# A fused mixing and routed feed-forward kernel: loads, prologue and bias table in a new order, and tile 30's residual added by VectorE

## The edit

The loads are dealt out anew: A/router and W1 to ScalarE's queue, W2 and a b2 broadcast to all partitions to GpSimd's, so the sync queue has only cond and W0 ahead of W_base. The warming of TensorE (14 transposes in four places) becomes four matmuls of 32 columns at the start. The PE, ScalarE and VectorE orders of the prologue change with it: b2 is added by VectorE, W_base's first high part is made by ScalarE, the copy of the kernel matrices by VectorE, the bias rows come by a transpose of the bias columns, and Exp has no early table load. GpSimd copies the bias rows and builds its bias table before tile 5's remainder. VectorE adds the residual to tile 30's second half; TensorE adds it to tile 31's second half alone.

```diff
@@ -11,7 +11,7 @@
...
 
-WARM = {"start": 8, "condT": 2, "h1": 3, "h2": 1}
+WARM = 4
 
@@ -152,11 +152,11 @@
...
 
-        xT_bank = (U0 + 1, 1)
+        xT_bank = (U0 + 1, 3)
         def xT_ps_of(t):
...
 
-        w_banks = [banks[:, c] for c in range(OB)]
+        w_banks = [banks[:, b] for b in (0, 1, 2, 1)]
         arT = banks[:, R1, 0:DC * SM]
@@ -190,7 +190,7 @@
...
 
-        halves = ((26, 0), (27, 0), (26, 1), (27, 1), (28, 1), (28, 0), (29, 0), (29, 1), (30, 0), (31, 0))
+        halves = ((26, 0), (27, 0), (26, 1), (27, 1), (28, 1), (28, 0), (29, 0), (29, 1), (30, 0), (30, 1), (31, 0))
         HALVED = halves[0][0]
@@ -272,9 +273,6 @@
...
             sp.dma_start(W0_sb[:], W0).then_inc(ld_w0, 16)
-            sp.dma_start(W1_sb[:], W1).then_inc(ld_w1, 16)
-            sp.dma_start(ar_sb[0:R, :], A_w).then_inc(ld_ar, 16)
-            sp.dma_start(ar_sb[R:SM, :], router_w).then_inc(ld_ar, 16)
             load_wb(0)
@@ -307,15 +305,13 @@
...
                     sp.wait_ge(final_ok, t + 1)
-                elif t < LATE:
+                elif t < LAST:
                     sp.wait_ge(final_half_ok, max(half_no(t, 0), half_no(t, 1)))
...
                 else:
-                    if t == LATE:
-                        sp.wait_ge(final_act_ok, 1)
                     sp.dma_start(out_t[t], out_sb[:, t % OBUFS, :]).then_inc(stored[t % OBUFS], 16)
@@ -377,6 +373,8 @@
...
                                pattern=[[-1, P]], channel_multiplier=1).then_inc(ident_ok, 1)
+            pool.dma_start(W2_sb[:], W2).then_inc(ld_w2, 16)
+            pool.dma_start(b2_bc[:], b2.unsqueeze(0).to_broadcast([P, KC])).then_inc(ld_b2, 16)
             pool.dma_start(kwn[:], weight.rearrange("(c k) o i one -> (k o) c (i one)", c=KCH)).then_inc(ld_kw, 16)
@@ -418,8 +416,6 @@
...
             pool.wait_ge(al_ok, 2)
-            low_x(5)
-            pool.wait_ge(xT_lp_ok, 3)
             bias_rows_of(0)
@@ -427,6 +423,8 @@
...
             pool.wait_ge(sbias_p_ok, 1)
+            low_x(5)
+            pool.wait_ge(xT_lp_ok, 3)
             for p in range(2, PAIRS):
@@ -513,7 +511,7 @@
...
                 mix(t, 1, r1_bank(t))
-                if t >= LATE:
+                if t == LAST:
                     pe.wait_ge(ld_x[t % XBUFS], 16 * (t // XBUFS + 1))
@@ -550,7 +548,7 @@
...
                 for _ in range(n):
-                    pe.transpose(banks[:, U0, 0:P], ident[:], ident[:])
+                    pe.matmul(banks[:, U0, 0:CH], warm[:], warm[:, 0:CH], start=True, stop=True)
 
@@ -561,39 +559,34 @@
...
                 pe.wait_ge(ld_x[t], 16)
-                if t == 1:
-                    pe.wait_ge(wT_l_ok, 2)
                 for k in range(DC):
...
 
+            pe.wait_ge(warm_set, 1)
+            keep_busy(WARM)
             pe.wait_ge(ident_ok, 2)
-            keep_busy(WARM["start"])
             pe.wait_ge(ld_cond, 16)
             pe.transpose(pz[:, 0:P], cond_sb[:], ident[:]).then_inc(condT_ps, 1)
-            keep_busy(WARM["condT"])
-            pe.wait_ge(ld_w0, 16)
-            pe.wait_ge(condT_ok, 1)
-            pe.matmul(pz[:, P:2 * P], W0_sb[:], condT[:], start=True, stop=True).then_inc(h1_ps, 1)
-            keep_busy(WARM["h1"])
-            pe.wait_ge(ld_w1, 16)
-            pe.wait_ge(h1_ok, 1)
-            pe.matmul(pz[:, 0:P], W1_sb[:], h1T[:], start=True, stop=True).then_inc(h2_ps, 1)
-            keep_busy(WARM["h2"])
-            transposes_w(0)
-            transposes_w(1)
-            pe.wait_ge(ld_w2, 16)
-            pe.wait_ge(ld_b2, 16)
-            pe.wait_ge(ones_set, 1)
-            pe.wait_ge(h2_ok, 1)
-            pe.matmul(pz[:, P:P + KC], h2T[:], W2_sb[:], start=True, stop=False)
-            pe.matmul(pz[:, P:P + KC], ones_row[:], b2_row[:], start=False, stop=True).then_inc(clog_ps, 1)
             pe.wait_ge(ld_ar, 32)
...
             last.then_inc(arT_ps, 1)
+            pe.wait_ge(ld_w0, 16)
+            pe.wait_ge(condT_ok, 1)
+            pe.matmul(pz[:, P:2 * P], W0_sb[:], condT[:], start=True, stop=True).then_inc(h1_ps, 1)
+            transposes_w(0)
+            pe.wait_ge(wsum_a_ok, 1)
+            pe.wait_ge(ld_w1, 16)
+            pe.wait_ge(h1_ok, 1)
+            pe.matmul(wsum_bc, wsum_a[:].to_broadcast([SM, P]), ident[0:SM, 0:SM], start=True, stop=True)
+            pe.matmul(pz[:, 0:P], W1_sb[:], h1T[:], start=True, stop=True).then_inc(h2_ps, 1)
+            transposes_w(1)
+            pe.wait_ge(ld_w2, 16)
+            pe.wait_ge(h2_ok, 1)
+            pe.matmul(pz[:, P:P + KC], h2T[:], W2_sb[:], start=True, stop=True).then_inc(clog_ps, 1)
             transposes_x(0)
@@ -601,20 +594,15 @@
...
             transposes_x(1)
-            pe.wait_ge(cexp_ok, 1)
-            pe.wait_ge(wsum_a_ok, 1)
-            pe.matmul(wsum_bc, wsum_a[:].to_broadcast([SM, P]), ident[0:SM, 0:SM],
-                      start=True, stop=True).then_inc(wsum_bc_ps, 1)
             product(0, 0)
+            transposes_w(2)
             pe.wait_ge(sel_ok, 1)
...
                       start=True, stop=True).then_inc(attcol_ps_ok, 1)
-            transposes_w(2)
-            product(1, 0, 0, DC // 2)
             transposes_w(3)
-            product(1, 0, DC // 2, DC)
+            product(1, 0)
             pe.wait_ge(wsum_s_ok, 1)
@@ -622,10 +610,11 @@
...
             pe.wait_ge(kbblk_ok, 1)
-            pe.matmul(aggb_col_ps, kbblk[:].rearrange("p s o -> p (s o)"), attm[:], start=True, stop=True)
-            pe.matmul(aggb_row_ps, attm[:], kbblk[:].rearrange("p s o -> p (s o)"),
+            pe.matmul(aggb_col_ps, kbblk[:].rearrange("p s o -> p (s o)"), attm[:],
                       start=True, stop=True).then_inc(aggb_ps, 1)
             product(1, 1)
+            pe.wait_ge(aggb_col_ok, 1)
+            pe.transpose(aggb_row_ps, aggb_col[:], ident[:]).then_inc(aggb_row_ps_ok, 1)
             product(2, 0)
@@ -733,51 +722,49 @@
...
             def final_second(t):
-                act.wait_ge(tail_ps, t + 2 if t == LAST else t + 1)
+                act.wait_ge(tail_ps, t + 2)
                 act.wait_ge(stored[t % OBUFS], 16 * (t // OBUFS))
...
 
+            act.dma_start(ar_sb[0:R, :], A_w).then_inc(ld_ar, 16)
+            act.dma_start(ar_sb[R:SM, :], router_w).then_inc(ld_ar, 16)
             act.dma_start(b0_col[:], b0.unsqueeze(1)).then_inc(ld_b0, 16)
+            act.dma_start(W1_sb[:], W1).then_inc(ld_w1, 16)
             act.dma_start(b1_col[:], b1.unsqueeze(1)).then_inc(ld_b1, 16)
-            act.dma_start(W2_sb[:], W2).then_inc(ld_w2, 16)
-            act.dma_start(b2_row[:], b2.unsqueeze(0)).then_inc(ld_b2, 16)
             act.wait_ge(one_set, 1)
             act.activation(gelu_one[:], one[:], ACT.Gelu)
+            act.wait_ge(arT_ps, 1)
+            act.activation(WT_h[:, :, 0, OH:OH + SM], arT.rearrange("p (c s) -> p c s", c=DC),
+                           ACT.Copy).then_inc(arT_h_ok, 1)
             act.wait_ge(ld_b0, 16)
...
             act.activation(h1T[:], pz[:, P:2 * P], ACT.Gelu, bias=b0_col[:, 0:1]).then_inc(h1_ok, 1)
+            high_w(0)
             act.wait_ge(ld_b1, 16)
...
             act.activation(h2T[:], pz[:, 0:P], ACT.Gelu, bias=b1_col[:, 0:1]).then_inc(h2_ok, 1)
-            act.activation(exp_one[:], one[:], ACT.Exp)
             high_w(1)
-            act.wait_ge(arT_ps, 1)
-            act.activation(WT_h[:, :, 0, OH:OH + SM], arT.rearrange("p (c s) -> p c s", c=DC),
-                           ACT.Copy).then_inc(arT_h_ok, 1)
+            high_x(0)
             act.wait_ge(cnmax_ok, 1)
-            act.activation(cexp[:], pz[:, P:P + KC], ACT.Exp, bias=cnmax[:, 0:1],
-                           accum_out=csum[:, 0:1]).then_inc(cexp_ok, 1)
-            high_x(0)
-            act.wait_ge(kwrep_ps_ok, 1)
-            act.activation(kwrep[:].rearrange("p k o -> p (k o)"), kwrep_ps, ACT.Copy).then_inc(kwrep_ok, 1)
+            act.activation(cexp[:], clog[:], ACT.Exp, bias=cnmax[:, 0:1], accum_out=csum[:, 0:1]).then_inc(cexp_ok, 1)
             high_x(1)
-            sum_w(1)
             high_u(0, 0)
+            high_w(2)
             act.wait_ge(attcol_ps_ok, 1)
             act.activation(attcol[:].rearrange("p t k -> p (t k)"), attcol_ps, ACT.Copy).then_inc(attcol_ok, 1)
-            high_w(2)
             high_w(3)
+            sum_w(1)
             high_u(1, 0)
...
             act.activation(attm[:], attm_ps, ACT.Copy).then_inc(attm_ok, 1)
-            sum_w(2)
             high_x(2)
...
             high_matrices(0)
-            sum_w(3)
+            sum_w(2)
             high_u(1, 1)
             high_x(3)
+            sum_w(3)
             high_u(2, 0)
@@ -825,9 +812,8 @@
...
             high_mT(15)
-            final_second(LATE)
             final_second(LAST)
-            act.wait_ge(final_act_ok, 2)
+            act.wait_ge(final_act_ok, 1)
             act.dma_start(out_t[LAST][:, OH:O], out_sb[:, LAST % OBUFS, OH:O]).then_inc(stored[LAST % OBUFS], 16)
@@ -909,10 +895,7 @@
...
             def low_w(c):
```

(46 more changed lines are left out.)

## The program it belongs to

```python
def cond_part(x, emb, W0, b0, W1, b1, W2, b2, weight, bias_k):
    h = gelu(emb @ W0 + b0)
    h = gelu(h @ W1 + b1)
    att = softmax(h @ W2 + b2, axis=-1)                 # (128, 8)
    agg_w = einsum('bk,koi->boi', att, weight[..., 0])  # 32 x 32 for each b
    agg_b = att @ bias_k
    return einsum('boi,bih->boh', agg_w, x) + agg_b[:, :, None]

def ffn(x, W_base, b_base, A_w, B_w, router_w, cores):
    result = einsum('bsd,od->bso', x, W_base) + b_base
    ax = einsum('bsd,rd->bsr', x, A_w)
    probs = softmax(einsum('bsd,ed->bse', x, router_w), axis=-1)
    per_expert = einsum('bsr,erq->bseq', ax, cores)
    mixed = einsum('bseq,bse->bsq', per_expert, probs)
    return result + einsum('bsr,or->bso', mixed, B_w) * 2.0

out = x + ffn(cond_part(x, cond, ...), ...)
```

## Where the time went without the edit

| | us |
|---|---|
| median of three runs | 158.63 |
| lowest and highest | 158.35, 158.68 |
| profiled execution, its own time | 158.68 |
| span of the profile | 156.9 |
| busy PE / DVE / POOL / ACT | 148.3 / 132.4 / 117.1 / 77.5 |

### Profiler output for the unedited kernel

How to read it: one execution, slowest core, us unless ns; L and a number is a source line. 1 busy time by engine, 2 the same in 40 slices (tenths; PEclk the granted TensorE clock), 3 DMA queues, 4 the chain that set the end, 5 groups by cost and what they waited for, 6 DMA issues and landing times.

```text
span 156.9 us, 3627 instructions
## 1 busy us (share of the span) xinstructions
PE 148.3 (95%) x1160; PEld 144.7 (92%) x1160; DVE 132.4 (84%) x274; ACT 77.5 (49%) x236; POOL 117.1 (75%) x162
## 2 busy tenths in 40 slices
PE   6989899995999999999999999999999999998991
PEld 5779799895999999999999999999999999997990
DVE  3584978992999989999998999999999999967781
ACT  3585748634445545463627264545445454634421
POOL 7774596499999999879797978879787878795100
PEclk9999999999999999999999999999999999999999
DMA  4999914199989292929375665648342516030315
GB/s 72 274 275 193 200 23 142 40 309 214 257 272 257 85 281 109 255 101 261 124 231 178 203 198 195 205 168 240 107 165 77 191 65 205 13 131 0 134 45 222
DMA packets 27552, 26.34 MB, mean 168 GB/s; under 512 B 2756, under 2 KB 18884, under 8 KB 27534
## 3 DMA queue, kind: packets, MB, share of 16 engines
q1 hardware_dynamic: 26764, 25.87, 58.2%
q0 software_dynamic: 192, 0.11, 0.4%
q10 hardware_dynamic: 578, 0.14, 0.4%
HBM read 17.67 MB, written 8.39 MB: 166 GB/s over the span
## 4 chain that ended last, share of the span: by engine, by line
PE 82%; DVE 6%; POOL 4%; ACT 2%; issue 2%; DVEq 0%; POOLq 0%; ACTq 0%
PE banks L476 54%; PE banks L487 14%; PE banks L544 4%; PE banks L553 2%; PE pz L525 2%; DVE z L880 2%; DVE WT_l L836 1%; PE pz L533 1%; PE banks L558 1%; DVE u_l L836 1%; PE pz L534 1%; POOL sbias L427 1%; POOL xT_l L331 1%; ACT xT_h L693 1%; ACT u_h L699 1%
## 5 line engine op out<-in xcount | busy, mean ns | idle before, releaser
L476 PE MATMUL banks<-WT_h,xT_h 128*128 128x280 f32 (+1 forms) x256 | 75.1, 293 | 2.4 <-DVE u_l L836 2.0
L476 PE MATMUL banks<-WT_l,xT_h 128*128 128x280 f32 (+1 forms) x256 | 73.2, 286 | 0.0
L476 PE MATMUL banks<-WT_h,xT_l 128*128 128x280 f32 (+1 forms) x256 | 73.1, 285 | 0.0
L476 PEld LDWEIGHTS banks<-WT_h,xT_h 128*128 128x128 f32 x256 | 48.1, 188 | 3.4 <-DVE u_l L836 2.6
L699 ACT ACTIVATE u_h<-banks 128x280 fp32r<-128x280 f32 (+1 forms) x64 | 25.1, 393 | 49.0 <-PE banks L476 48.7
L476 PEld LDWEIGHTS banks<-WT_l,xT_h 128*128 128x128 f32 x256 | 48.2, 188 | 0.0
L476 PEld LDWEIGHTS banks<-WT_h,xT_l 128*128 128x128 f32 x256 | 48.1, 188 | 0.0
L331 POOL TENSOR_TENSOR xT_l<-xT,xT_h 128x512 fp32r<-128x512 f32 x29 | 37.7, 1299 | 4.7 <-ACT xT_h L693 2.6
L836 DVE TENSOR_TENSOR u_l<-banks,u_h 128x280 fp32r<-128x280 f32 (+1 forms) x64 | 27.5, 430 | 9.1 <-ACT u_h L699 8.5
L845 DVE STREAM_TRANSPOSE xT<-x_re 128x512 f32<-128x512 f32 x30 | 33.2, 1106 | 0.3 <-issue 0.3
L880 DVE SCALAR_TENSOR_TENSOR z<-small,rinv,eprob 128x128 f32<-128x128 f32 x32 | 25.5, 835 | 1.6
(11 more groups left out here) (126 smaller groups left out, 200.9 us busy)
## 6 DMA issues: line engine op xcount, KB each, us to landing
x_sb<-in_x_dram SPq DMA_DIRECT2D x32, 256.0 KB, 3.3
out_dram<-out_sb SPq DMA_DIRECT2D x31, 256.0 KB, 2.0
x_re<-in_x_dram SPq DMA_DIRECT2D x60, 128.0 KB, 3.9
Wb_sb<-in_L_ffn_W_base_dram SPq DMA_DIRECT2D x4, 256.0 KB, 4.1
W_sb<-in_L_cond_W_dram SPq DMA_DIRECT2D x2, 64.0 KB, 2.4
out_dram<-out_sb ACTq DMA_DIRECT2D x1, 128.0 KB, 2.2
out_dram<-out_sb SPq DMA_DIRECT2D x1, 128.0 KB, 2.3
cond_sb<-in_cond_dram SPq DMA_DIRECT2D x1, 64.0 KB, 2.3
```

The costliest lines, as they stand in the source:

```text
L476: last = pe.matmul(u_ps_of(t, h), a[:, t % TBUFS, c, :], w[:, c, h, 0:COLS[h]], start=(c == 0 and n == 0), stop=(c == DC - 1 and n == 2))
```

## A guess before measuring

Loads, VectorE and ScalarE were taken to bound the prologue, TensorE the rest from the first second-half product on. Savings of 2.7 (prologue) + 1.3 (GpSimd's order) = 4.0 us gave 154.6 us, range 153.2 to 156.8.

## Timing with the edit

About level: a run takes 0.41% more time than it did.

| | before | after |
|---|---|---|
| median us | 158.64 (7 runs, 158.35 to 158.71) | 159.23 (7 runs, 158.85 to 159.78) |
| ratio | 1 | 1.0041, 95% interval 1.0022 to 1.0059 |
| profiled execution, its span | 158.68, 156.9 | 159.78, 158.0 |
| busy PE / DVE / POOL / ACT | 148.3 / 132.4 / 117.1 / 77.5 | 149.6 / 133.9 / 118.0 / 77.2 |

What follows compares the result with a forecast made beforehand.

Steps and rivals of the forecast that it cites:

- The prologue would start the products 2.7 us earlier: Prologue: the second-half product that waited for VectorE's last weight remainder until 16.38 should begin near 13.7, saving 2.7 us.
- The cast moved off VectorE: Prologue: ScalarE instead of VectorE casts the first W_base tile, taking 0.69 us off VectorE.
- Half the matmul pace in the prologue: Prologue: fewer, smaller warm-ups let TensorE's clock fall to half over some 5 us of work, about 159.6 us; slower: 0.05.
- GpSimd's bias table in its idle time: Bias rows and 1.33 us table before tile 5's remainder; TensorE's 1.6 us wait near 38 us falls to 0.3, saving 1.3.
- Tile 30's end: At the end, TensorE loses one residual matmul (0.2 us), VectorE gains a serial half addition (0.38 us); counted as zero.
- The late Exp table and the moved copies: Mid-prologue Exp load and VectorE's kernel-matrix copy eat only the att path's spare; likelier miss: VectorE or Exp takes 1 to 2 us.

## Review

### Why the prediction was wrong

The forecast was 154.6 us from 158.6; measured was 159.23. The main cause is the new load order: it puts the first 256 KB tiles of W_base ahead of the small loads of the prologue, which then take 3 to 6 us longer to land. Made alone on the kernel before, it takes the time from 158.6 to 162.4 us. Put back in the changed kernel, it takes it from 159.2 to 157.9 us.

- **The prologue would start the products 2.7 us earlier: this step failed, and with the wrong sign.** Its first half held: W_base was issued 1.36 us earlier and its transposes began at 5.27 instead of 6.40 us. The step from there, that the rest follows W_base, did not. The sum had priced what W_base gained by going first and nothing for what now goes behind it. b1 (0.5 KB, issued at 2.67) landed at 9.97 and cost the Gelu of h2 a wait of 2.96 us. The time from issue to landing rose from 3.5 to 7.9 us for the kernel matrices and from 3.3 to 8.9 for b_base. With W_base and the x tiles behind it issued 1.8 to 1.9 us later and nothing else changed, these were 4.1 and 4.8 us. Tile 0's second product began at 19.68 us instead of 16.38: 3.3 us lost where 2.7 were forecast as won. In time, the whole change is 2.6 us behind GpSimd's new order alone (159.23 against 156.60 us).
- **The cast moved off VectorE, counted at its full 0.69 us, was mis-sized too.** In the kernel before, cast and gap took 7.35 to 8.07 us. ScalarE's cast of the same tile takes 0.60 us (6.43 to 7.03 after the change), and VectorE's remainder still waits for it, to 7.06. On that path the move saves 0.1 us; what VectorE's free time was worth elsewhere is not shown.
- **Half the matmul pace in the prologue was named as the way to end slower; it came true in part.** The forecast took the clock for full throughout before. It was not: full speed came at 6.95 us in the kernel before and at 16.70 in the changed one, and the first product took 3.10 us instead of 1.75. It was not only the missing warm-ups, as the forecast had it: with every warm-up in place and only the load order changed, full speed came at 17.14 us and the product took the same 3.10 us. So part of what the load order costs is this pace. With the loads back in time, full-width warm-ups and dummy transposes brought full speed to 5.59 us and the time from 157.85 to 156.85 us: the second cause, worth about 1.0 us, from four executions of which one did not gain. With dummy work alone (159.55) the clock fell again before the first product, so that run does not price it. The 159.6 named for this case lies near the measured 159.2 by luck: it added 5 us for the pace to 154.6 and nothing for late loads.
- **No single late load was the cause.** With b0 and b1 first, W1 was last (159.1); with the kernel matrices first too, b_base (159.6). Holding W_base back left W_base itself late (159.5). Taking away one wait showed the next.
- **GpSimd's bias table in its idle time, forecast at 1.3 us: right, undersized.** That part alone on the kernel before gave 156.60 us, 2.1 us won. The stretch between the first two core matmuls shrank from 10.51 to 8.56 us; of TensorE's wait of 1.6 us, of which the sum had left 0.3, nothing remained.
- **Tile 30's end, forecast at zero: right in the two traces.** From the last core matmul to the end it is 6.0 us before and after. It wasn't run alone.
- **The late Exp table and the moved copies**, feared to take back 1 to 2 us, were not separated. The chains that ended last in the changed kernel and in the best run pass through neither of them. Nor can their share be had from sums, since the parts do not add: the load order (+3.8) and GpSimd's order (-2.1) alone would make 160.3 where 159.2 was measured, and in the changed kernel the load order is worth 1.4 us and not 3.8.

What stays open: the best run (loads back, dummy work) was 156.85 us, 0.25 above GpSimd's order alone. In this form the new order of the engines' work showed no gain of its own, so the 2.7 us of the prologue are missing even with both causes taken away (putting the loads back also gives up the 1.36 us of earlier issue); whether another load order fits it better was not tried.

### What to carry to other kernels

When a large load is moved up in the queues, list every small load that now stands behind it, on all queues, and price their landing; loads of 0.5 to 32 KB issued 0.8 to 2.6 us after the first of two 256 KB tiles took 5.5 to 8.9 us to land here. When a prologue has several chains of nearly the same length, judge a change by putting the whole of it back: mending one late load at a time showed nothing. And look at the start-to-start time of equal matmuls beside the granted clock: at the start of a kernel the row can read 1.00 where the trace has no entry yet and TensorE runs at half pace.

### What the runs showed of the hardware

- Loads issued from different engines delay each other. With W_base and x issued 1.8 to 1.9 us later on the sync queue, and ScalarE's and GpSimd's queues as they were, b_base from GpSimd's queue landed in 4.8 us instead of 8.9. The Trainium skill, "DMA: Bandwidth & Descriptors", section "Issuing engines are not separate DMA queues", states that all DMAs run on the same 16 engines and interleave; the trace agrees, with b_base's landing going from 3.3 to 8.9 us. It calls the time saved by a second issuing engine small; here spreading the issue brought W_base forward by 1.36 us, and the new load order alone cost 3.8.
- The longer W_base's head start, the longer a small load took in the changed kernel; the head start was not varied by itself. There, where W_base was issued at 1.66 us, W2 (4 KB, issued at 1.71) took 3.9 us to land, b2 (2.41) 5.5, b1 (2.67) 7.3, the kernel matrices (2.95) 7.9, the kernel bias (3.65) 8.0 and b_base (4.28) 8.9. In the kernel before, b_base was issued 0.18 us behind W_base and took 3.3.
- The pace was half in the changed kernel up to 16.70 us, where the trace's first entry of the clock stands; TensorE had been at work without a gap from 10.5. The 1.00 that the views write for the time before is filled in: the starts of the matmuls (0.233 us apart, then 0.128) turn where the entries begin, at 14.59 us with the loads put back and at 15.95 with W_base held back. In the run with dummy work alone, TensorE was at full speed from 4.52, idled 1.4 us from 8.4, and the entries show half from 11.34 to 14.76, as the starts do.
- Kernels with this prologue vary more: 158.85 to 159.78 for the changed kernel, 157.06 to 159.22 with W_base held back and dummy work, against 158.35 to 158.71 before (one execution of the kernel before, among those beside the other runs, took 160.37). The profiled executions alone would have ranked some of these kernels wrongly: 158.37 for b0 and b1 first against 158.50 with the loads put back, where the medians are 159.11 and 157.85.
